# Cutting the dense 32x32 matmul units of a macaron block into halves, spread over more places of TensorE's schedule

## The chip, the cores and the metric

The kernel is written for one Trainium2 chip and runs on one of its cores. The metric is the device time of one execution in microseconds (us), the median of several runs. A core has TensorE (PE; its weight loads are listed as PEld), VectorE (DVE), ScalarE (ACT), GpSimd (POOL) and SyncE (SP), which issues DMAs.

## The reference

All data are float32. x has shape (8, 1024, 256).

```python
x = x + 0.5 * ffn(layernorm(x))
x = x + attn(layernorm(x))
x = x + 0.5 * ffn(layernorm(x))

def ffn(x):                       # recurrent over axis 0 (8 steps), c: [1024, 256]
    step: f, i = sigmoid(x_t wf + c uf + bf), sigmoid(x_t wi + c ui + bi)
          c = f * c + i * tanh(x_t wc + c uc + bc)
    return tanh(x wo + c_final uo + bo)

def attn(x):                      # 16 heads of 16, recurrent over the 1024 tokens
    static = x @ W.T; k = q = rmsnorm(x per head)
    step: S = lam * S; S += beta * k (v - k^T S); o = q^T S      # v = -static
    return layernorm(static + o) * w + b
```

## The kernel before

The 1024 tokens are cut into eight blocks of 128. A block passes the first ffn (8 time steps t), then the preparation of the attention, then the chain of 64 hops (two per 32 tokens) that carries the state S, then the second ffn. One step counter i = 8 b + t orders everything. Blocks b = 0 to 5 run the first ffn alone, with preparation beside it (`first_pe`, `first_act`, `first_dve`; "solo blocks"). From i = 48 the hops run too (`second_pe` and its fellows; "hop blocks"), and from i = 64 the second ffn.

The work of an ffn step on PE is 12 matmuls on x (X) and 12 on c (C), all 128x128 at L445; float32 makes two matmul entries of each in the trace. X does not wait for the step before, C does. The gates are read by ScalarE (L462, L469), the cell is updated by VectorE (L484, L488, L490). At a block's end come four h groups (L512) and cterm (L497), which VectorE reads in `dve_cterm` and `dve_h`.

Preparation for the attention comes in named pieces, which are laid into the steps by hand in the table PERIOD. It gives for each t four parts, and for each piece how many blocks behind the current one it works. The table CLOSE does so for a block's end. In the solo blocks PE walks: half of X, part 0, half of X, part 1, half of C, part 2, half of C, part 3. In the hop blocks it walks, in each step: hop states (L1058), two thirds of C, hop update (L1075), the rest of C, and then four times a quarter of the next step's X followed by a part. ScalarE and VectorE walk the same tables: solo, parts 0 to 2 ahead of the step's gates and part 3 behind; in the hop blocks all behind the gates. At a solo block's end PE walks h 0, CLOSE part 0, h 1, part 1, the transposes of the next block, h 2, part 2, cterm, h 3, part 3. In the hop blocks CLOSE parts 0 and 1 stand together, and so do 2 and 3 after the transposes.

The pieces that the change touches:

- `ta0` to `ta7`: eight units per block, each 64 matmuls in 32x32 tiles (L868, 128 entries in the trace and as many weight loads) into bank 6 or 7. The letters abcd name quarters of 16. The banks' evacuation is done with the quarter d, by ScalarE for even units (L829) and by VectorE for odd ones (L808).
- `g0` to `g3`: Gram matrices of a block, 32 matmuls in 64x32 tiles each (L704), into both banks 6 and 7; evacuated by ScalarE (L753) and then VectorE (L630) with the quarter d.

Others nearby: `gt0`, `gt1` (transposes L839, wait for g3's evacuation), `inv1` to `inv3` (long series on VectorE, L790 and L793), `lt` (transposes L665), `kt` (L684), `tt` (L851), `v` (L675), `km` (masks on the keys).

```python
if name in UNITS and "d" in parts and int(name[2]) % 2 == 1:
```

A piece that lacks the quarter d is thus nothing on the evacuating engines, and a piece that lacks the quarter a takes no new bank.

Of the kernel before, what the change touches and what calls it, by code (L numbers as in the profile page):

```python
# [130 lines left out]
class Bank:  # L131


    def __init__(self, k, ps, sem):
# [1 line left out]


PERIOD = {0: ([], [(2, "g3abcd")], [], [(1, "ln2_late")]),
# [7 lines left out]
CLOSE = ([], [(2, "ta3abcd")], [], [(1, "g2abcd")])  # L146
S_PIECES = (4, 5)
GRAMS = ("g0", "g1", "g2", "g3")
UNITS = tuple(f"ta{m}" for m in range(8))
# [26 lines left out]
def fill_table():  # L176
# [11 lines left out]
    def singles(banks, *keys):  # L188
        for key in keys:
            k = turn.get(banks, 0)  # L190
            put(banks[k % len(banks)], *key)
            turn[banks] = k + 1
# [6 lines left out]
    def four(name, n, js=range(4)):  # L199
        return [(name, n, j) for j in js]  # L200

    def piece(name, n):
        name, parts = unit_of(name)
        if not 0 <= n < NB or (parts and "a" not in parts):
            return
        if name[:2] in ("gt", "tt", "lt", "kt"):
            singles((4, 5), *four(name[:2], n, pair_of(name)))
        elif name == "al":
            singles((4, 5), ("al", n))
        elif name in ("v01", "v23"):  # L210
            singles((4, 5), *four("v", n, (0, 1) if name == "v01" else (2, 3)))
        elif name in GRAMS:
            pairs((6, 7), ("g", n, int(name[1])))
        elif name in UNITS:
            m = int(name[2])
            put(6 + m % 2, "ta", n, m)

    singles((4, 5), *four("fr1", 0))
    for b in range(SOLO):
# [8 lines left out]
        for part in range(4):  # L228
            if part == 2:
                singles((4, 5), *four("fr1", b + 1, (0, 1)))  # L230
            for behind, name in CLOSE[part]:
                piece(name, b - behind)
        singles((4, 5), ("ct1", b))
    for i in range(JOIN, END):
# [10 lines left out]
        if t == TILE - 1:  # L245
            for part in range(4):
                if part == 2 and n + 1 < NB:
                    singles((4, 5), *four(*(("fr1", b + 1) if n + 1 < 0 else ("fr2", n + 1)), (0, 1)))
                for behind, name in CLOSE[part]:
                    piece(name, b - behind)  # L250
# [5 lines left out]
def build(nc, x, weights, cols, rows, lanes, out):  # L256
    ctx = ExitStack()
    with ctx:
# [619 lines left out]
        def pieces(eng, b, names, prep, solve):  # L878

            for behind, name in names:  # L880
                if 0 <= b.n - behind < NB:
                    prep(eng, b.n - behind, name)
                    solve(eng, b.n - behind, name)
# [52 lines left out]
        def first_dve(dve):  # L936
            for b in blocks(SOLO):
                for t in range(8):
# [5 lines left out]
                    pieces(dve, b, PERIOD[t][3], prep_dve, solve_dve)  # L944
                pieces(dve, b, CLOSE[1], prep_dve, solve_dve)
                ff.dve_cterm(dve, b)
# [5 lines left out]
                ff.dve_h(dve, b, 3)  # L952
                pieces(dve, b, CLOSE[3], prep_dve, solve_dve)
                ff.dve_x(dve, b, 2)
# [9 lines left out]
        def first_pe(pe):  # L964
            for b in blocks(SOLO):
# [13 lines left out]
                ff.pe_h(pe, b, 0)  # L979
                pieces(pe, b, CLOSE[0], prep_pe, solve_pe)  # L980
                ff.pe_h(pe, b, 1)
                pieces(pe, b, CLOSE[1], prep_pe, solve_pe)
                ff.pe_front(pe, b.ahead(1), (0, 1))
# [571 lines left out]
```

## Time and profile before

| | |
|---|---|
| median of 3 runs | 1370.87 us (1369.59 to 1371.25) |
| profiled execution | 1371.25 us, span 1369.5 us |
| PE busy | 1263.5 us, 92% |
| PEld busy | 1167.3 us, 85% |
| VectorE busy | 878.1 us, 64% |
| ScalarE busy | 666.4 us, 49% |
| granted TensorE clock, mean | 0.982 |

The span runs from the first to the last instruction of the program. Busy time of PE includes pipelined matmuls whose ends are modelled. "Idle before" is the engine's idle time right before an instruction, with what ended it; "issue" means that nothing the profile shows was waited for. The clock is the share of full speed that was granted to TensorE.

### The profile page before, as it was taken

The page shows a single profiled execution, that of the slowest core. Times are in us where ns is not written, and L with a number is a line of the kernel's source. Part 1 is how long each engine was busy: PE and PEld are TensorE (multiplying, and loading weights), DVE is VectorE, ACT ScalarE, POOL GpSimd, SP SyncE. Part 2 cuts the span into 40 slices and gives each one's busy share as a digit, 9 for nine tenths or more (in the row PEclk, how much of TensorE's full clock was granted, in tenths as well). Part 3 has the DMA queues.
Part 4 walks back from the last instruction along what each step waited for, and adds up shares of the span by engine and source line. Part 5 has one row for each costly group of instructions (what it writes and reads, how often), then busy time and mean ns, then how long its engine had stood idle before and what let it go on. Part 6 is the DMA issues. An engine that isn't in the chain of part 4 may idle for free.

```text
span 1369.5 us, 58093 instructions
## 1 busy us (share of the span) xinstructions
PE 1263.5 (92%) x25763; PEld 1167.3 (85%) x25763; DVE 878.1 (64%) x2147; ACT 666.4 (49%) x1623; POOL 269.5 (20%) x350
## 2 busy tenths in 40 slices
PE   6999999999999999998898899899899999999896
PEld 5989998989989888787777788888789989898886
DVE  3656886868879676577658764953445546464632
ACT  3244444454434535544463555355365756655432
POOL 0113112021311111112503230230130405050500
PEclk9999999999999999999998999999999999999999
DMA  4010201122121223242214223324234233333000
GB/s 146 1 62 32 65 33 66 64 80 73 42 80 50 102 68 92 67 140 66 83 47 162 65 74 117 92 77 138 73 95 150 65 112 102 109 102 108 1 32 31
DMA packets 72378, 108.36 MB, mean 79 GB/s; under 512 B 12352, under 2 KB 49472, under 8 KB 70080
## 3 DMA queue, kind: packets, MB, share of 16 engines
q1 hardware_dynamic: 72128, 104.65, 23.9%
q8 instruction: 203, 3.33, 1.0%
q14 instruction: 47, 0.39, 0.1%
HBM read 53.74 MB, written 50.86 MB: 76 GB/s over the span
## 4 chain that ended last, share of the span: by engine, by line
PE 67%; DVE 18%; ACT 8%; issue 5%; DVEq 0%; ACTq 0%
PE ps L445 37%; PE ps L512 7%; PE ps L868 5%; PE ps L1058 4%; PE ps L1075 3%; ACT gates L462 3%; PE ps L675 3%; ACT zbd L1092 2%; DVE prod L790 2%; DVE inv L793 2%; DVE ln_bn L83 2%; PE ps L405 2%; PE ps L704 1%; DVE hs L526 1%; DVE ffn_rows L537 1%
## 5 line engine op out<-in xcount | busy, mean ns | idle before, releaser
L445 PE MATMUL ps<-cst,wt 128*128 128x128 f32 x2688 | 348.7, 282 | 3.5 <-DVE cst L490 3.4
L445 PEld LDWEIGHTS ps<-cst,wt 128*128 128x128 f32 x2688 | 318.7, 194 | 14.6 <-DVE cst L490 4.1
L445 PE MATMUL ps<-ffn_rows,wt 128*128 128x128 f32 x2304 | 295.7, 281 | 10.8 <-DVE hs L526 4.1
L445 PEld LDWEIGHTS ps<-ffn_rows,wt 128*128 128x128 f32 x2304 | 275.9, 194 | 20.8 <-issue 13.2
L462 ACT ACTIVATE gates<-ps,colv 128x128 f32<-128x128 f32 x448 | 128.0, 369 | 188.7 <-PE ps L445 188.5
L484 DVE TENSOR_TENSOR fc<-gates,cst 128x256 f32<-128x256 f32 x112 | 56.1, 501 | 223.5 <-ACT gates L462 223.5
L1161 POOL TENSOR_TENSOR ffn_rows<-ffn_rows,rowv 128x256 f32<-128x256 f32 x64 | 52.0, 851 | 351.3 <-DMA ffn_rows<-x_scratch 351.3
L1092 ACT ACTIVATE zbd<-ps,mask 32x256 f32<-32x256 f32 x252 | 104.0, 458 | 10.7 <-PE ps L1075 7.6
L868 PE MATMUL ps<-inv_cols,kv 32*32 32x32 f32 x8192 | 88.7, 194 | 18.5 <-issue 16.9
L868 PEld LDWEIGHTS ps<-inv_cols,kv 32*32 32x32 f32 x8192 | 79.2, 104 | 30.5 <-issue 20.9
L445 PE MATMUL ps<-kg_rows,wt 128*128 128x128 f32 x768 | 95.1, 278 | 6.6 <-DVE hs_more L526 3.5
L445 PEld LDWEIGHTS ps<-kg_rows,wt 128*128 128x128 f32 x768 | 89.2, 192 | 10.3 <-issue 5.8
L512 PE MATMUL ps<-wt,ffn_rows 128*128 128x256 f32 x384 | 91.8, 384 | 5.8 <-DVE hs L526 3.0
L1084 ACT COPY e<-ps 128x512 f32<-128x512 f32 x64 | 37.5, 585 | 118.9 <-PE ps L1058 118.9
L1058 PE MATMUL ps<-zbd,xsb 128*32 128x64 f32 x4096 | 86.3, 239 | 7.4 <-issue 7.3
L83 DVE BATCH_NORM_STATS2 ln_bn<-ffn_rows 128x6 f32<-128x256 f32 x256 | 86.6, 411 | 9.2 <-DMA ffn_rows<-x 8.7
L1058 PEld LDWEIGHTS ps<-zbd,xsb 128*32 128x32 f32 x4096 | 75.9, 149 | 19.3 <-issue 14.2
L488 DVE TENSOR_TENSOR ig<-gates 128x256 f32<-128x256 f32 x128 | 61.3, 479 | 44.7 <-ACT gates L469 41.7
L101 POOL TENSOR_SCALAR key_rows<-ffn_rows,ln_stats 128x256 f32<-128x256 f32 x64 | 39.2, 628 | 256.5 <-PE ps L839 207.1
L512 PEld LDWEIGHTS ps<-wt,ffn_rows 128*128 128x128 f32 x384 | 70.0, 190 | 17.5 <-ACT gates L462 4.2
L650 POOL TENSOR_TENSOR kg_rows<-key_rows,g_tok 128x512 f32<-128x512 f32 x32 | 47.2, 1501 | 188.1 <-DVE key_rows L604 188.1
L1099 DVE TENSOR_TENSOR zbd<-ps,mask 64x1024 f32<-64x1024 f32 x63 | 76.2, 1210 | 7.6 <-PE ps L1075 7.6
(123 smaller groups left out, 1793.7 us busy)
## 6 DMA issues: line engine op xcount, KB each, us to landing
xs_scratch<-xs_out SPq DMA_DIRECT2D x32, 512.0 KB, 3.5
xsb<-xs_scratch SPq DMA_DIRECT2D x256, 64.0 KB
ffn_rows<-x SPq DMA_DIRECT2D x32, 256.0 KB, 3.6
x_scratch<-ffn_rows SPq DMA_DIRECT2D x32, 256.0 KB, 2.8
kg_scratch<-kg_rows SPq DMA_DIRECT2D x32, 256.0 KB, 2.8
kgb<-kg_scratch SPq DMA_DIRECT2D x256, 32.0 KB, 2.3
e_scratch<-e SPq DMA_DIRECT2D x256, 32.0 KB
ffn_rows<-e_scratch SPq DMA_DIRECT2D x8, 1024.0 KB
```

Of the source, the lines that this page charges most:

```text
L83: link(dve.bn_stats(stats[:, b, 0:6], src[:, b, :]))
L445: mm = pe.matmul(banks[g][:, col:col + P], wt[:, w, k, m * P:(m + 1) * P], rhs, start=(x in (0, FI)), stop=(k == KT - 1 and (t == 0 or x > ...
L462: a = act.activation(gates[q][:, g, m * P:(m + 1) * P], fi[:, g * D + m * P:g * D + (m + 1) * P], ACT.Sigmoid, bias=bias[:, g, m:m + 1])
L484: a = dve.tensor_tensor(fc, gates[q][:, 0, :], cst, ALU.mult)
L488: dve.tensor_tensor(ig, gates[q][:, 1, :], gates[q][:, 2, :], ALU.mult).then_inc(self.products, 1)
L512: mm = pe.matmul(h_b[j][:, e * D:(e + 1) * D], self.xnT[b.n % len(self.xnT)][:, k, 2 * j + e, :], wt[:, WO, k, :], start=(e == 0 and k == ...
L650: pool.tensor_tensor(kg_rows.rearrange("p (b h d) -> p b h d", h=H, d=HD)[:, 2 * r:2 * r + 2, :, :], key_rows.rearrange("p (b h d) -> p b ...
L868: mm = pe.matmul(dst.ps[32 * c:32 * c + 32, 32 * k:32 * k + 32], kv_of(n)[tok, lane, :], invT[tok, lane, :], start=True, stop=True, skip_g ...
L1058: mm = pe.matmul(E_BANK[32 * g:32 * g + 32, 64 * kk:64 * kk + 64], xs_cols[:, k // C, k % C, C * a:C * a + 2 * C], zbd[:, k, :], start=Tru ...
L1092: act.activation(zbd[rows, C:2 * C, cols], S_BANKS[rows, :, cols], ACT.Copy, scale=mask4[rows, c:c + 1]).then_inc(z_done, 1)
L1099: dve.tensor_tensor(zbd[0:64, 0:C, :].rearrange("p k (c d) -> p k c d", c=SETS), S_BANKS[0:64, :, :].rearrange("p k (c d) -> p k c d", c=S ...
L1161: pool.tensor_tensor(xt[p][:, r, :], xt[p][:, r, :], rowv[:, 2, :], ALU.add).then_inc(post_done, 1)
```

## The change

The two tables PERIOD and CLOSE are rewritten; nothing else is. All units `ta0` to `ta7` and the Gram pieces `g0` and `g2` are given as two halves, ab and cd, in successive parts. The computation is the same, and so is the number of matmuls. The second half of ta1 goes from t = 5 to t = 6, that of ta6 from t = 2 to t = 3, the first half of ta3 and of g2 one part earlier in CLOSE. The evacuations follow the cd halves.

```diff
 PERIOD = {0: ([], [(2, "g3abcd")], [], [(1, "ln2_late")]),
-          1: ([(2, "gt0")], [(3, "ta4abcd"), (1, "lc2")], [], [(2, "gt1"), (2, "inv1"), (1, "apply")]),
-          2: ([(3, "ta5abcd")], [], [(3, "ta6abcd")], [(1, "lt0"), (2, "inv2")]),
-          3: ([(1, "lt1"), (1, "square")], [(3, "ta7abcd")], [(2, "al")], [(1, "v01"), (2, "inv3")]),
+          1: ([(2, "gt0")], [(3, "ta4ab"), (1, "lc2")], [(3, "ta4cd")], [(2, "gt1"), (2, "inv1"), (1, "apply")]),
+          2: ([(3, "ta5ab")], [(3, "ta5cd")], [(3, "ta6ab")], [(1, "lt0"), (2, "inv2")]),
+          3: ([(3, "ta6cd"), (1, "lt1"), (1, "square")], [(3, "ta7ab")], [(3, "ta7cd"), (2, "al")], [(1, "v01"), (2, "inv3")]),
           4: ([(1, "v23"), (1, "sums")], [(1, "rms")], [(2, "tt0")], [(2, "tt1"), (1, "key")]),
-          5: ([(1, "keys")], [(2, "ta0abcd")], [], [(2, "ta1abcd"), (-1, "ln1")]),
-          6: ([(1, "kt0")], [(2, "ta2abcd"), (1, "km0")], [], [(1, "kt1"), (-1, "lc1")]),
-          7: ([(1, "g0abcd"), (-1, "ap0")], [], [(1, "g1abcd"), (-1, "ap1")], [(1, "km1")])}
-CLOSE = ([], [(2, "ta3abcd")], [], [(1, "g2abcd")])
+          5: ([(1, "keys")], [(2, "ta0ab")], [(2, "ta0cd")], [(2, "ta1ab"), (-1, "ln1")]),
+          6: ([(1, "kt0"), (2, "ta1cd")], [(2, "ta2ab"), (1, "km0")], [(2, "ta2cd")], [(1, "kt1"), (-1, "lc1")]),
+          7: ([(1, "g0ab"), (-1, "ap0")], [(1, "g0cd")], [(1, "g1abcd"), (-1, "ap1")], [(1, "km1")])}
+CLOSE = ([(2, "ta3ab")], [(2, "ta3cd")], [(1, "g2ab")], [(1, "g2cd")])
```

## Rows read from the trace of the kernel before

**Rows 1.** The page: busy times, and the instruction queue (packets, MB, share).

```profile
PE 1263.5 (92%) x25763; PEld 1167.3 (85%) x25763; DVE 878.1 (64%) x2147; ACT 666.4 (49%) x1623; POOL 269.5 (20%) x350
...
q8 instruction: 203, 3.33, 1.0%
```

**Rows 2.** Busy time of each engine by stretch, then clock, DMA share, GB/s.

```profile
50.00:474.00 424.00, 407.73 (x7490) 382.24 (x7488) 324.36 (x795) 193.16 (x460) 84.51 (x108) 1.00 0.17 60
474.00:1002.00 528.00, 476.17 (x12452) 431.22 (x12456) 341.02 (x763) 267.32 (x619) 108.74 (x136) 0.95 0.30 92
```

**Rows 3.** Timeline of PE in solo block 5, and the page's group of L868.

```profile
403.41 1.50 PE L445 MATMUL ps<-ffn_rows,wt 128*128 128x128 f32 x12
404.85 1.29 PE L868 MATMUL ps<-inv_cols,kv 32*32 32x32 f32 x128
406.06 1.60 PE L445 MATMUL ps<-ffn_rows,wt 128*128 128x128 f32 x12
...
L868 PE MATMUL ps<-inv_cols,kv 32*32 32x32 f32 x8192 | 88.7, 194 | 18.5 <-issue 16.9 <-DVE key_rows L630 1.2
```

**Rows 4.** Timeline of PE over the start of solo block 5.

```profile
388.15 2.94 PE L445 MATMUL ps<-ffn_rows,wt 128*128 128x128 f32 x24
...
396.02 0.69 PE L839 MATMUL ps<-ident,key_rows 128*128 128x128 f32 x4 [1.43 <-DVE key_rows L630]
```

**Rows 5.** Timeline of VectorE over the end of solo block 4.

```profile
375.44 0.88 DVE L630 SCALAR_TENSOR_TENSOR key_rows<-ps,mask,key_rows 128x256 f32<-128x256 f32 x2 [1.84 <-ACT key_rows L753]
...
385.45 0.42 DVE L520 TENSOR_TENSOR cterm<-ps,rowv 128x256 f32<-128x256 f32 x1 [2.85 <-PE ps L497]
...
392.43 2.71 DVE L83 BATCH_NORM_STATS2 ln_bn<-ffn_rows 128x6 f32<-128x256 f32 x8
395.06 0.86 DVE L630 SCALAR_TENSOR_TENSOR key_rows<-ps,mask,key_rows 128x256 f32<-128x256 f32 x2
```

**Rows 6.** Timeline of PE around g0 and g1, solo block 4 and block 6.

```profile
373.75 1.15 PE L704 MATMUL ps<-key_half,key_cols 64*32 64x128 f32 x64 [0.23 <-DVE key_rows L630]
...
571.35 1.99 PE L512 MATMUL ps<-wt,ffn_rows 128*128 128x256 f32 x8
```

**Rows 7.** The groups of the two hop matmuls, by line and form.

```profile
L1058 PE MATMUL ps<-zbd,xsb 128*32 128x64 f32 x4096 | 86.3, 239 | 7.4 <-issue 7.3
...
L1075 PE MATMUL ps<-e,kgb 32*64 32x64 f32 x4032 | 73.9, 220 | 3.3 <-issue 2.7 <-ACT e L1084 0.2
```

**Rows 8.** Timeline of PE, stalls in the hop blocks and what follows them.

```profile
501.36 0.27 PE L868 MATMUL ps<-inv_cols,kv 32*32 32x32 f32 x9 [0.27 <-issue]
...
620.83 0.62 PE L868 MATMUL ps<-inv_cols,kv 32*32 32x32 f32 x49 [2.78 <-issue]
...
633.32 1.94 PE L665 MATMUL ps<-ident,key_rows 128*128 128x128 f32 x8 [2.72 <-DVE zbd L1099]
...
673.24 0.38 PE L868 MATMUL ps<-inv_cols,kv 32*32 32x32 f32 x21 [0.88 <-issue]
673.55 1.83 PE L1058 MATMUL ps<-zbd,xsb 128*32 128x64 f32 x64
...
732.43 2.93 PE L445 MATMUL ps<-ffn_rows,wt 128*128 128x128 f32 x12
...
919.35 0.46 PE L1058 MATMUL ps<-zbd,xsb 128*32 128x64 f32 x12 [0.57 <-issue]
...
955.62 1.22 PE L1058 MATMUL ps<-zbd,xsb 128*32 128x64 f32 x64 [1.15 <-issue]
...
971.56 0.85 PE L868 MATMUL ps<-inv_cols,kv 32*32 32x32 f32 x43 [3.38 <-issue]
```

**Rows 9.** Busy time by stretch, columns as in rows 2.

```profile
608.20:631.20 23.00, 19.62 (x601) 17.95 (x599) 21.98 (x40) 9.79 (x25) 12.36 (x16) 0.93 0.34 106
673.50:678.20 4.70, 4.70 (x94) 4.37 (x83) 0.75 (x1) 0.59 (x1) 0.00 (x0) 0.64 0.11 26
```

**Rows 10.** Timeline of VectorE at the end of t=1, block 8.

```profile
735.84 1.29 DVE L774 TENSOR_TENSOR inv<-ps,mt 128x512 f32<-128x512 f32 x2 [2.69 <-PE ps L839]
```

## The prediction, made before the change was run

> **What bounds the kernel now.** First the busy table of the page [rows 1]: TensorE is busy 92% of the span, the next engine 64%. Its busy time includes pipelined matmuls, so I then cut the span into the stretches between which the program changes its manner [rows 2]. Up to 474 us (solo blocks 0 to 5) PE is busy 96% of 424 us at a granted clock of 1.00. There a microsecond more of matmul work is a microsecond more of time, unless it falls in one of the few waits. From 474 to 1002 us, where the recurrent hops run beside the rest, PE is busy 90% and the clock is 0.95. The edited pieces end at about 984 us, so nothing after 1002 us changes. Then I asked the groups what ended PE's idle time [rows 3, 7]. Before the 32x32 matmuls of L868 PE idles 18.5 us, 16.9 of it "issue": no semaphore is awaited, the instructions are not there. L1058 adds 7.3 us and L1075 2.7 us of the same, 26.9 us in all. A unit of L868 is 128 matmul and 128 weight-load instructions in 1.3 us, far denser than the 24 of twelve L445 matmuls in 1.5 us. So I read the stalls as instruction supply falling behind two dense units in a row. The edit thins these bursts, and puts more changes between kinds of matmul into PE's stream. The two sides must be summed.
>
> **Price of one more piece.** In a solo block a whole unit stands between L445 matmuls [rows 3]. Pitch of L445: 24 matmuls after a dense unit take 2.94 us, 12 take 1.60, so (2.94 - 1.60) / 12 = 0.112 us. From the start of the twelve at 403.41 their pitches end at 404.75; L868 starts at 404.85, 0.10 late. From there to the next L445 is 1.21 us, and those twelve take 1.60 instead of 1.50, 0.10 more. The unit costs 0.10 + 1.21 + 0.10 = 1.41 us. Inside, 1.29 us of busy less the 0.19 mean of one matmul is 1.10 us for 127 pitches. So 1.41 - 1.10 = 0.31 us belongs to entering and leaving, and I pay it again for each cut. The bounds: 0, if it shrinks with the unit, and 0.41, if the lost overlap of the ends (1.29 + 1.60 - the 2.81 from start to end, about 0.1) is lost too. I take 0.31 since the page rows show the delays at the two edges.
> The Trainium skill (TensorEngine Tiling (Array Packing), Key Properties) says that changing the tiling mode drains TensorE, while changing the tile within a mode does not. That speaks for a price by the edge, and against this edit. If the price went by the matmul instead, the cuts would cost 0.
>
> **Solo blocks, up to 474 us.** Unit pieces ta0 to ta3 of the block two back run in blocks 2 to 5 (16), ta4 to ta7 of three back in blocks 3 to 5 (12): 28 cuts x 0.31 = **8.7 us**. In CLOSE, g2's first half moves ahead of the cterm matmul. VectorE's chain starts at cterm (385.45) and runs without a real pause through h, x and the statistics (2.71 us at 392.43) to the g3 evacuation at 395.06 [rows 5]; PE waits for that, 1.43 us, before the transposes gt0 at 396.02 [rows 4]. So whatever delays cterm delays gt0, and what follows cterm is absorbed in the wait. A whole gram takes 1.15 us busy [rows 6], with the edges (0.10 on the way in, 0.10 on the way out, less 0.07 of overlap) some 1.29; half is (1.29 - 0.31) / 2 + 0.31 = 0.80. Five blocks hold g2: **4.0 us** (0 if the chain has slack). The second half of g0 now runs 12 L445 matmuls later, so its evacuation has less cover before g1. At present g1 waits 0.23 us on VectorE [rows 6]. From the end of that gram (373.75 + 1.15) to the end of its second evacuation (375.44 + 0.88) is 1.4 us [rows 5, 6]. The cover left is twelve matmuls, 1.34 us, about 0.1 short; VectorE itself was the late one before. I take 0.15 x 5 = **0.8 us**. Bound: the full 1.3 us each, 6.5. What changes order for evacuations (ta1 on VectorE, ta6 on ScalarE go one step later) has other pieces between it and the banks' next use and costs nothing; if that cover were gone it would be one evacuation, 0.75 us, each time. Solo sum **+13.5 us**.
>
> **Hop blocks, 474 to 1002 us, costs.** 32 units are cut there (ta3 is not: its halves are adjacent, as are g2's). Six (ta5, ta6 of blocks 7 to 9) lie where VectorE sets the pace: from 608.2 to 631.2 it is busy 22.0 of 23 us [rows 9], and PE waits 2.72 us for its zbd before the transposes at 633.32 [rows 8]. Three (ta4 to ta6 of block 10) only use up part of a supply stall. The other 23 cost 23 x 0.31 = **7.1 us**. They include ta4 ahead of gt1, for which VectorE waits 2.69 us in block 8 [rows 10]. g0: free in blocks 7 and 8, where ScalarE's normalisation is the late one; in block 6 nothing is waited now, and the cover between g0 and g1 falls from 1.99 us [rows 6] to half of it, against the 1.4 us of the evacuation and its handing on: with the late start, **0.9 us**.
>
> **Hop blocks, gains.** Of the 26.9 us of "issue", 8.7 us (2.78 before 620.83 [rows 8], and three more at t=2 and t=3 of blocks 8 and 9) lie under VectorE's busy stretch: worth nothing, the wait at 633.32 only grows. 7.0 us lie in block 10, in four stalls from 955.62 to 971.56 [rows 8]. 3.5 us lie at places whose burst isn't thinned. There remain eight stalls, 7.7 us, the first before 501.36 and the last before 919.35 [rows 8]: 0.27, 1.19, 1.87, 0.88, 1.35, 0.82, 0.75 and 0.57. At t=5 the burst shrinks by 128 instructions (half of ta1 goes to t=6), at t=2 too (half of ta6 goes to t=3), and at t=1 ta4 is spread over more time. Take 673.24: the unit stopped 21 matmuls (42 instructions) short, while 128 now come later. The supply would be in time. I count all **7.7 us**. After four of these PE runs slower: after 673.24 the granted clock is 0.64 over 4.7 us [rows 9], part of it at 1.2 instead of 2.4 GHz, with L1058 at 1.83 us where 1.22 is usual [rows 8]. 4.7 x 0.36 = 1.7 us at most; I take 1.5. Likewise 1.4, 1.2 and 1.3 us (at 732.43 twelve L445 take 2.93 for the 1.60 of [rows 3]): **5.4 us**. In block 10 the first two stalls fall on a unit and a hop whose order stays; of the 3.38 us before 971.56 the thinner burst takes 1.5, of the 0.85 some 0.8: **2.3 us**. Sum of gains 15.4 us.
> On supply the Trainium skill (Runtime: NRT & Kernel Launch, Instruction fetch mechanics) says that instructions arrive in blocks of 256 and that the fetch is mostly hidden. The trace has the block size (203 packets of 3.33 MB together, for 51.5 thousand matmuls and loads [rows 1]), but not the hiding: 26.9 us are idle. By the page there is no stall to remove, and the edit would cost its whole 21.5 us.
>
> **Sum.** 13.5 + 7.1 + 0.9 - 15.4 = +6.1 us. The profiled execution took 1371.25 us (span 1369.5), 0.4 over the median of 1370.87. So 1371.25 + 6.1 = 1377.35; I say **1377.3 us**.
>
> **Rivals.**
> 1. The stalls are late packets, not dense bursts: they stay. For it: in block 10 PE waited 3.38 us at one point, and 1.15 us after a single unit. Against: 17 of the 26.9 us stand inside L868 itself, and the solo blocks, with their thinner stream, have 0.3 us of them. Only the costs count, less some 3 us of cuts that fall into these waits: 13.5 + 8.0 - 3 = +18.5, 1390 us.
> 2. The other side: the two edges cost far less for short units, as loads overlap the drain. For it: L868 and L445 matmuls overlap by their ends in every row. Then 51 cuts x 0.31 = 15.8 us fall away: 6.1 - 15.8 = -9.7, 1361.5 us. It decides at 6.1 / 51 = 0.12 less, a price of 0.19 us a cut.
> 3. VectorE's cover over blocks 7 to 9 is thinner than I read, and its 8.7 us of stalls count: 6.1 - 8.7 = -2.6, 1368.7 us. For it: VectorE idled 2.69 us for gt1 in block 8, so a faster PE moves its chain too. Against: 22.0 busy of 23. Its near relative, cterm's chain with slack, gives 6.1 - 4.0 = +2.1, 1373.4.
> 4. The g0 halves uncover the evacuation fully and clock drops follow: +6.5 + 1 = 1384.
>
> **Numbers.** 0.2% is 2.7 us, about what a measurement of this kernel tells from none. Forecast 0.49 (own range 1374 to 1383), rival 1 0.14, rival 2 0.10, rival 3 with its relative 0.16, rival 4 0.11. Slower: forecast, 1, 4, less the forecast's own low edge: 0.73. Within 0.2%: most of rival 3: 0.15. Faster: rival 2 and a little of 3: 0.12. Range 1366 to 1389: it reaches from most of 3 to nearly all of 1.
>
> **What would show each step.** In the new profile L868 at about 64 x 2 entries of 0.75 us, L445 twelves between them at 1.60; starts of solo blocks 3 to 5 longer apart by 3.4 us (8 x 0.31 + 0.80 + 0.15); the wait before gt0 grown by 0.5 us with cterm 0.8 later. L868's "issue" idle down from 16.9 to under 6 us, clock from 474 to 1002 us above 0.95, the wait for zbd in blocks 7 and 8 longer. I am wrong if solo blocks keep their length (price of a cut), if "issue" stays above 20 us (supply), or if blocks 7 to 9 shrink by their stalls (cover).

## The result and the profile after

| | before | after |
|---|---|---|
| median | 1370.23 us (4 runs, 1365.95 to 1371.25) | 1389.88 us (4 runs, 1383.11 to 1394.92) |
| ratio after / before | | 1.0157, 95% interval 1.0127 to 1.0188 |
| profiled span | 1369.5 us | 1388.8 us |
| granted clock, mean | 0.982 | 0.975 |

The change makes the kernel slower by about 20 us. The forecast was 1377.3 us with a range up to 1389: the direction is right, the size is not, and the median lies 0.9 us above the range. Ratios here and below leave out runs in the chip's slower state; there was one such run (1384.27 us, among the 12 of the hop part alone).

Where the 19.3 us of the two profiled executions lie is read in three cuts. First the solo blocks, by the cterm matmuls (L497) that close blocks 0, 3, 4 and 5. In the timeline of PE before:

```profile
70.93 1.03 PE L497 MATMUL ps<-wt,cst 128*128 128x256 f32 x4
...
300.97 1.03 PE L497 MATMUL ps<-wt,cst 128*128 128x256 f32 x4
...
384.39 1.03 PE L497 MATMUL ps<-wt,cst 128*128 128x256 f32 x4
...
467.77 1.03 PE L497 MATMUL ps<-wt,cst 128*128 128x256 f32 x4
```

and after:

```profile
68.13 1.03 PE L497 MATMUL ps<-wt,cst 128*128 128x256 f32 x4
...
306.29 1.13 PE L497 MATMUL ps<-wt,cst 128*128 128x256 f32 x4
...
392.95 1.13 PE L497 MATMUL ps<-wt,cst 128*128 128x256 f32 x4
...
481.25 1.13 PE L497 MATMUL ps<-wt,cst 128*128 128x256 f32 x4
```

From block 0's cterm to block 5's it was 396.84 us and is now 413.12: **+16.3**. Block 0's came 2.8 us earlier after, which is chance: in the 14 traces of this study it lies between 68.1 and 72.6 us, whatever the tables say. From cterm to cterm the traces agree better: the nine others with the old tables in the solo blocks have 396.2 to 397.6 us. Second the hop stretch, from the first recorded hop of block 6, t=1, to that of block 11, t=0, and the places inside it that changed most. Before (columns as in rows 2; the whole stretch, then block 7 t=2 and 3, block 7 t=6, block 8 t=2 and 3, block 10 t=2):

```profile
481.70:1020.42 538.72, 487.19 (x12681) 441.08 (x12680) 344.06 (x780) 275.02 (x639) 111.98 (x140) 0.96 0.30 92
608.43:642.72 34.29, 28.79 (x771) 26.38 (x770) 30.99 (x72) 13.72 (x30) 12.36 (x16) 0.90 0.26 80
...
673.55:686.58 13.03, 12.85 (x328) 12.00 (x321) 6.88 (x24) 7.27 (x16) 0.00 (x0) 0.87 0.28 85
...
736.18:769.58 33.40, 29.07 (x771) 26.54 (x770) 30.98 (x72) 13.62 (x30) 11.63 (x16) 0.90 0.23 68
955.62:973.92 18.30, 12.41 (x433) 11.26 (x432) 8.12 (x15) 4.70 (x12) 4.01 (x6) 0.91 0.44 146
```

After, the same places:

```profile
495.28:1039.87 544.59, 499.22 (x12682) 446.95 (x12681) 343.43 (x780) 275.48 (x639) 112.71 (x140) 0.95 0.29 91
620.84:659.29 38.45, 31.98 (x771) 28.77 (x770) 30.86 (x72) 13.58 (x30) 12.21 (x16) 0.82 0.24 70
...
689.59:707.26 17.67, 15.43 (x392) 13.77 (x384) 10.26 (x36) 8.53 (x17) 0.00 (x0) 0.85 0.20 62
754.36:790.33 35.97, 31.14 (x770) 28.11 (x769) 30.91 (x72) 13.60 (x30) 12.36 (x16) 0.86 0.25 79
982.19:992.81 10.62, 10.62 (x369) 9.76 (x369) 5.35 (x9) 4.00 (x11) 0.00 (x0) 1.00 0.63 176
```

The stretch takes 544.6 instead of 538.7 us: **+5.9**, where the prediction has 8.0 - 15.4 = -7.4. One pair of executions does not settle the size: the same stretch with the old tables took 533.1, 533.7 and 540.1 us in three traces of the experiments below. The rest after it is as long as before (348.9 for 349.0). So 16.3 - 2.8 + 5.9 is the 19.3, within rounding. Inside the stretch single steps changed by more, both ways: block 10, t=2 became 7.7 us shorter, blocks 7 and 8 became 4.2 and 2.6 us longer at t=2 and 3, and block 7, t=6 became 4.6 us longer. VectorE and ScalarE are no busier in blocks 7 and 8 at t=2 and 3; the clock is lower.

Third the groups, against [rows 1, 3, 7]:

```profile
PE 1288.5 (93%) x25763; PEld 1177.2 (85%) x25763; DVE 874.5 (63%) x2147; ACT 666.3 (48%) x1623; POOL 270.5 (19%) x350
...
L868 PE MATMUL ps<-inv_cols,kv 32*32 32x32 f32 x8192 | 100.1, 196 | 8.4 <-issue 7.0 <-DVE key_rows L630 1.2
...
L1058 PE MATMUL ps<-zbd,xsb 128*32 128x64 f32 x4096 | 83.9, 235 | 4.3 <-issue 4.2
...
L1075 PE MATMUL ps<-e,kgb 32*64 32x64 f32 x4032 | 73.6, 220 | 3.1 <-issue 2.3 <-ACT e L1084 0.7
```

"issue" fell from 26.9 to 13.5 us, with the same number of matmuls. PE is busy 25 us longer. The idle time was halved and the kernel still lost: what was saved in stalls came back as longer units, longer waits and a slower clock.

The price of a cut can be read directly, in solo block 5 as in [rows 3], and the wait at its start, as in [rows 4]:

```profile
404.68 1.74 PE L839 MATMUL ps<-ident,key_rows 128*128 128x128 f32 x8 [1.90 <-DVE key_rows L630]
...
413.95 1.50 PE L445 MATMUL ps<-ffn_rows,wt 128*128 128x128 f32 x12
415.38 0.75 PE L868 MATMUL ps<-inv_cols,kv 32*32 32x32 f32 x64
416.07 1.60 PE L445 MATMUL ps<-ffn_rows,wt 128*128 128x128 f32 x12
```

From one L445 to the next it is 2.12 us; less twelve pitches of 0.112 and plus the 0.10 by which the second twelve are longer, a half unit costs 0.88 us. Two are 1.76, against 1.41 for the whole: 0.35 us a cut. That is not the price everywhere. Some whole units ran slower inside than the 1.29 us of [rows 3]. One is ta4 of block 4, in the kernel before:

```profile
315.01 1.63 PE L868 MATMUL ps<-inv_cols,kv 32*32 32x32 f32 x128
```

and its first half, in the trace of the experiment with g2 whole:

```profile
317.86 0.75 PE L868 MATMUL ps<-inv_cols,kv 32*32 32x32 f32 x64
```

From the L445 ahead of ta4 to the transposes of gt1 it is 5.77 us in both: this cut cost nothing.

The wait before gt0 is 1.90 instead of 1.43 us. And the transposes behind it take 1.74 us instead of 1.14: the clock fell. The window behind the wait:

```profile
404.80:408.20 3.40, 3.40 (x18) 3.40 (x19) 3.16 (x16) 0.00 (x0) 0.00 (x0) 0.53 0.42 154
```

At 0.53, nearly all of the 3.4 us run at 1.2 instead of 2.4 GHz. This happened in solo blocks 2 and 5, and not in 3 and 4, whose wait is as long, and it is so in all three traces in which g2 is cut in the solo blocks.

The same thing, larger, stands in block 7 at t=3. Before, behind the row at 633.32 in [rows 8]:

```profile
635.05 1.41 PE L445 MATMUL ps<-ffn_rows,wt 128*128 128x128 f32 x6
...
639.17 3.62 PE L675 MATMUL ps<-wt,key_cols 128*128 128x256 f32 x16
```

and after:

```profile
645.62 1.94 PE L665 MATMUL ps<-ident,key_rows 128*128 128x128 f32 x8 [6.03 <-DVE zbd L1099]
647.35 1.49 PE L445 MATMUL ps<-ffn_rows,wt 128*128 128x128 f32 x6
...
653.91 5.45 PE L675 MATMUL ps<-wt,key_cols 128*128 128x256 f32 x16
...
643.90:657.60 13.70, 11.98 (x164) 10.71 (x165) 8.81 (x34) 3.27 (x5) 0.00 (x0) 0.50 0.03 8
```

The wait for zbd grew from 2.72 to 6.03 us, and for 13.7 us, from its last part on, the clock is at half. The wait of 2.72 us already had slow matmuls behind it: the transposes took 1.94 us before too, and the first six L445 1.41, where 0.83 is usual. But the v matmuls (L675), a few us later, took 3.62 and now take 5.45. VectorE's chain, from the first read of gt1's result (L774) to zbd, took 631.97 - 608.29 = 23.68 us before and takes 23.77 now:

```profile
620.49 1.29 DVE L774 TENSOR_TENSOR inv<-ps,mt 128x512 f32<-128x512 f32 x2
...
644.26 1.21 DVE L1099 TENSOR_TENSOR zbd<-ps,mask 64x1024 f32<-64x1024 f32 x1
```

So the cover is as the prediction read it. What the longer wait did to the clock is what it left out. In block 8 the stalls at t=2 did not go (2.4 us, 3.1 before). Last, t=6 of block 7, where before no stall stood:

```profile
691.48 0.59 PE L1058 MATMUL ps<-zbd,xsb 128*32 128x64 f32 x22 [0.93 <-issue]
...
701.48 0.25 PE L868 MATMUL ps<-inv_cols,kv 32*32 32x32 f32 x4 [1.14 <-issue]
```

### The profile page after: what moved, and what is told of

Read it like the earlier page. It is cut to its first block, busy times and chain, and to the rows that moved or that the text cites. A ratio compares the mean times of both kernels' runs of the same rounds, so it can differ in the third digit from the quotient of the medians.

```text
span 1388.8 us, 58093 instructions
## 1 busy us (share of the span) xinstructions
PE 1288.5 (93%) x25763; PEld 1177.2 (85%) x25763; DVE 874.5 (63%) x2147; ACT 666.3 (48%) x1623; POOL 270.5 (19%) x350
## 4 chain that ended last, share of the span: by engine, by line
PE 70%; DVE 17%; ACT 6%; issue 4%; DVEq 0%; ACTq 0%
PE ps L445 39%; PE ps L512 7%; PE ps L868 5%; PE ps L1058 4%; PE ps L1075 4%; PE ps L675 3%; ACT gates L462 2%; DVE prod L790 2%; DVE inv L793 2%; PE ps L704 2%; DVE ln_bn L83 2%; PE ps L405 2%; ACT zbd L1092 2%; DVE hs L526 1%; PE ps L684 1%
## 5 line engine op out<-in xcount | busy, mean ns | idle before, releaser
L445 PE MATMUL ps<-cst,wt 128*128 128x128 f32 x2688 | 350.7, 282 | 4.3 <-DVE cst L490 3.4
L445 PEld LDWEIGHTS ps<-cst,wt 128*128 128x128 f32 x2688 | 317.8, 193 | 16.6 <-DVE cst L490 4.3
L445 PE MATMUL ps<-ffn_rows,wt 128*128 128x128 f32 x2304 | 304.8, 284 | 11.3 <-DVE hs L526 4.5
L445 PEld LDWEIGHTS ps<-ffn_rows,wt 128*128 128x128 f32 x2304 | 280.7, 196 | 22.1 <-issue 12.2
L484 DVE TENSOR_TENSOR fc<-gates,cst 128x256 f32<-128x256 f32 x112 | 52.9, 472 | 235.1 <-ACT gates L462 235.1
L868 PEld LDWEIGHTS ps<-inv_cols,kv 32*32 32x32 f32 x8192 | 84.9, 107 | 28.2 <-issue 13.7
L868 PE MATMUL ps<-inv_cols,kv 32*32 32x32 f32 x8192 | 100.1, 196 | 8.4 <-issue 7.0
L445 PE MATMUL ps<-kg_rows,wt 128*128 128x128 f32 x768 | 97.4, 280 | 6.5 <-DVE hs_more L526 3.5
L445 PEld LDWEIGHTS ps<-kg_rows,wt 128*128 128x128 f32 x768 | 90.3, 193 | 10.6 <-issue 5.8
L1058 PE MATMUL ps<-zbd,xsb 128*32 128x64 f32 x4096 | 83.9, 235 | 4.3 <-issue 4.2
L1058 PEld LDWEIGHTS ps<-zbd,xsb 128*32 128x32 f32 x4096 | 73.8, 148 | 16.3 <-issue 11.2
```

The source lines that it names most:

```text
L445: mm = pe.matmul(banks[g][:, col:col + P], wt[:, w, k, m * P:(m + 1) * P], rhs, start=(x in (0, FI)), stop=(k == KT - 1 and (t == 0 or x > ...
L484: a = dve.tensor_tensor(fc, gates[q][:, 0, :], cst, ALU.mult)
L868: mm = pe.matmul(dst.ps[32 * c:32 * c + 32, 32 * k:32 * k + 32], kv_of(n)[tok, lane, :], invT[tok, lane, :], start=True, stop=True, skip_g ...
L1058: mm = pe.matmul(E_BANK[32 * g:32 * g + 32, 64 * kk:64 * kk + 64], xs_cols[:, k // C, k % C, C * a:C * a + 2 * C], zbd[:, k, :], start=Tru ...
```

## The experiments

For the experiments the tables are split: the solo blocks read SOLO_PERIOD and SOLO_CLOSE, blocks from 6 on read PERIOD and CLOSE, so that each part of the change can be made alone. "New" is the changed table, "old" the one of before; in the kernels both solo tables stand on one line. All ratios are to the kernel before on the same chip, run alongside, with 95% intervals. Its median was 1368.49 us beside the first four experiments here (29 runs, 1357.9 to 1377.8), 1367.55 beside those with filled waits and the one with g2 whole, 1366.40 beside the uneven cut, t=5 to 7 and the moved ta6, and 1362.51 beside the last. So ratios are compared, and times only within such a group. A trace shows one execution.

**Solo part alone.**

```diff
-                for behind, name in PERIOD[t][part]:
+                for behind, name in SOLO_PERIOD[t][part]:
```

> New tables in the solo blocks 0 to 5 only, the old ones in the hop blocks. Theory A (a cut costs by the edge, 0.345 us as the trace of the changed kernel has it, and half of g2 before cterm costs 0.8 us a block): 28 x 0.345 + 5 x 0.8 + 0.8 = +14 us, start of block 6's hops about 13.6 us later, the rest of the kernel unchanged. Rival B (cuts are free where PE alone sets the pace, and the whole loss comes from the hop blocks): 0 us.

Measured: 1383.75 us (6 runs), ratio 1.0109 (1.0073 to 1.0145), +14.9 us. The stretch from block 0's cterm to block 5's is 483.11 - 70.14 = 412.97 us, as with the whole change.

**Hop part alone.** SOLO_PERIOD old, PERIOD and CLOSE new.

```diff
-SOLO_CLOSE = ([(2, "ta3ab")], [(2, "ta3cd")], [(1, "g2ab")], [(1, "g2cd")])
+SOLO_CLOSE = ([], [(2, "ta3abcd")], [], [(1, "g2abcd")])
```

and so for SOLO_PERIOD.

> Old tables in the solo blocks, new ones in the hop blocks. Theory A (the supply stalls at t=1 and t=2 go, but new ones come at t=6 and PE's longer wait at t=3 lowers its clock): +6 us. The forecast as made (stalls go, nothing comes in their place): -7 us. Rival B (all of the loss is here): +19 us.

Measured: 1374.94 us (12 runs), ratio 1.0041 (1.0010 to 1.0071), +5.6 us. The prediction's -7.4 is excluded. The two parts, 14.9 and 5.6 us, add up to 20.5; the ratio of the whole change makes 21.5. Block 7, t=3 is as in the whole change:

```profile
618.47:644.87 26.40, 20.44 (x394) 18.19 (x394) 19.42 (x52) 8.55 (x18) 5.49 (x7) 0.74 0.11 31
```

**Hop part, t=1 to 3 alone.** Steps 5 to 7 and CLOSE old.

```diff
-          5: ([(1, "keys")], [(2, "ta0ab")], [(2, "ta0cd")], [(2, "ta1ab"), (-1, "ln1")]),
+          5: ([(1, "keys")], [(2, "ta0abcd")], [], [(2, "ta1abcd"), (-1, "ln1")]),
...
-CLOSE = ([(2, "ta3ab")], [(2, "ta3cd")], [(1, "g2ab")], [(1, "g2cd")])
+CLOSE = ([], [(2, "ta3abcd")], [], [(1, "g2abcd")])
```

> Old tables everywhere but for t = 1, 2 and 3 of the hop blocks, which are cut as in the change. Theory A (t=1 to 3 gain in blocks 6, 8 and 10 and lose some 4 us to the clock in block 7; the loss of the hop blocks is in t=5 to 7): -3 to -8 us against the kernel before. Rival C (the longer wait at t=3 is what costs): +3 us or more.

Measured: 1365.27 us (12 runs), ratio 0.9984 (0.9955 to 1.0014). Block 10, t=2 keeps its gain (11.68 us instead of 18.30) and block 7, t=3 its loss (25.8 us instead of 19.2, the wait 5.8, the clock 0.74). Steps 2 and 3 of block 7 together take 38.2 us, 34.3 before. No difference to the kernel before is shown.

**ta1 whole at t=5 again.** I held that its second half, moved to t=6, causes the new stalls there.

```diff
-          5: ([(1, "keys")], [(2, "ta0ab")], [(2, "ta0cd")], [(2, "ta1ab"), (-1, "ln1")]),
-          6: ([(1, "kt0"), (2, "ta1cd")], [(2, "ta2ab"), (1, "km0")], [(2, "ta2cd")], [(1, "kt1"), (-1, "lc1")]),
+          5: ([(1, "keys")], [(2, "ta0ab")], [(2, "ta0cd")], [(2, "ta1abcd"), (-1, "ln1")]),
+          6: ([(1, "kt0")], [(2, "ta2ab"), (1, "km0")], [(2, "ta2cd")], [(1, "kt1"), (-1, "lc1")]),
```

> As the one with the new tables in the hop blocks only, but ta1 stays one unit at t=5, so that t=6 gets no 128 instructions more. Theory A (it is ta1's second half that makes the stalls of t=6): stalls of t=6 in blocks 7 and 8 gone with the low clock after them, some 6 us less than the kernel with new tables in all hop blocks, 0 us against before. Rival C (t=6 stalls because ta2 is cut, or by chance): no difference between the two.

Measured: 1373.52 us (12 runs), ratio 1.0039 (1.0008 to 1.0070): no different from the hop part alone. In the timeline of PE in block 7 the stalls do what the theory says: t=6 has none now. But t=5 has one again, and PE is slow behind it (L1058 in 1.94 us, usually 1.22), and the 6 us that the theory wants did not come:

```profile
674.43 0.54 PE L868 MATMUL ps<-inv_cols,kv 32*32 32x32 f32 x21 [1.21 <-issue]
674.90 1.94 PE L1058 MATMUL ps<-zbd,xsb 128*32 128x64 f32 x64
```

In block 7 the stall moved by a step and cost the same: t=5 and 6 together take 26.9 us, with ta1 cut (hop part alone) 27.1. In block 8 they take 25.9 and 29.0 us.

**The long wait filled.** Hop part as above; before lt1, in the wait for zbd, PE gets six matmuls in block 7 and one in block 8 whose result nobody reads. They go into a bank that is free at that time.

```diff
+        WARM_LT, WARM_TT = {6: 6, 7: 1}, {}
...
+                    warm_pe(pe, WARM_LT.get(n, 0), "ta", n - 2, 7)
```

with

```python
for _ in range(count):
    pe.matmul(bank[k].ps, ident, wt[:, WF].rearrange("p k d -> p (k d)"), start=True, stop=True,
              skip_group_check=True)
```

> New tables in the hop blocks only, and while PE waits for zbd at t=3 it runs matmuls whose result nobody reads (six of 128x512 in block 7, one in block 8, some 0.9 us each) into bank 7. Theory A (the wait itself costs nothing, since VectorE sets it; what costs is the low clock that follows a wait of 6 us): t=3 of block 7 goes from 26.4 to about 22.5 us at a clock near 1, t=4 and t=5 lose their 0.9, in all 4 to 5 us less than without these matmuls, about +1 us against before. Rival D (PE's work after the wait is slow for another reason, the clock only goes along): no gain, or up to 5 us more for the added work.

Measured: 1364.90 us (12 runs), ratio 0.9980 (0.9956 to 1.0004), against 1.0041 without. More work on PE, and about 8 us less time. In block 7, t=3 (the window, and the place of the wait in the timeline of PE; L661 are the added matmuls, L676 is what L665 was):

```profile
623.28:644.28 21.00, 20.41 (x405) 15.79 (x405) 19.40 (x52) 8.45 (x18) 5.46 (x7) 1.00 0.13 39
...
629.95 5.42 PE L661 MATMUL ps<-wt,ident 128*128 128x512 f32 x12
635.96 1.06 PE L676 MATMUL ps<-ident,key_rows 128*128 128x128 f32 x8 [0.59 <-DVE zbd L1112]
636.86 0.83 PE L445 MATMUL ps<-ffn_rows,wt 128*128 128x128 f32 x6
...
640.74 3.62 PE L686 MATMUL ps<-wt,key_cols 128*128 128x256 f32 x16
```

21.0 instead of 26.4 us, the clock 1.00 instead of 0.74; L445 is back at 0.83 and the v matmuls at 3.62. Steps 2 and 3 of block 7 together take 33.2 us, without the added matmuls 38.6, before 34.3. In the four traces with t=1 to 3 new and the wait left idle they take 37.2 to 38.6 us, in the three with it filled 33.1 to 33.2. This shows that the clock, not the wait as such, made the loss of these steps.

**t=1 to 3 new, and the waits filled at t=3 and t=4.** The other wait filled is that at t=4 of blocks 7 and 8, 3.2 us in the kernel before.

```diff
-        WARM_LT, WARM_TT = {6: 6, 7: 1}, {}
+        WARM_LT, WARM_TT = {6: 6, 7: 1}, {5: 3, 6: 3}
```

> New tables for t = 1 to 3 of the hop blocks only, with the unread matmuls at t=3 and, in blocks 7 and 8, three more in the wait of 3.2 us before the last tt transposes at t=4. Theory A: 4 us off at t=3 of block 7 and 1.5 us off at t=5 of blocks 7 and 8, so some 7 us less than the same tables without them, -9 us against before, the fastest of all. Rival D: no gain.

Measured: 1361.39 us (12 runs), ratio **0.9959 (0.9940 to 0.9979)**. This version beats both kernels. Block 7, t=3:

```profile
618.14:638.70 20.56, 20.41 (x406) 15.79 (x406) 18.97 (x50) 8.43 (x17) 5.03 (x6) 1.00 0.15 38
```

and t=5 of block 7 takes 11.15 us at a clock of 1.00 instead of 13.82 at 0.88. Block 8, whose t=5 to 7 is old here, has stalls at t=6, which takes 15.59 us (11.83 in the kernel before). Its timeline of PE:

```profile
791.34 0.65 PE L1071 MATMUL ps<-zbd,xsb 128*32 128x64 f32 x13 [1.74 <-issue]
```

**The kernel before with its waits filled.** Old tables throughout; two matmuls at t=3 of block 7, three at t=4 of 7 and 8.

```diff
+        WARM_LT, WARM_TT = {6: 2}, {5: 3, 6: 3}
```

> The kernel before, with two unread matmuls in the wait at t=3 of block 7 and three in the waits at t=4 of blocks 7 and 8. Theory A: t=5 of blocks 7 and 8 at full clock, 1.5 us each, t=3 of block 7 some 1.5 us: -3 to -5 us. Rival D: 0 or slower.

Measured: 1364.98 us (12 runs), ratio 0.9987 (0.9970 to 1.0004). Block 7, t=5 fell from 12.91 to 11.33 us, block 8's from 12.49 to 11.44. So of the 0.41% filling alone gives 0.13%, at most 0.30% by its interval. The version with the cuts at t=1 to 3 ran on the same chip, and its median is 3.6 us lower: the rest comes with these cuts.

**Solo part with g2 whole behind cterm.**

```diff
-SOLO_CLOSE = ([(2, "ta3ab")], [(2, "ta3cd")], [(1, "g2ab")], [(1, "g2cd")])
+SOLO_CLOSE = ([(2, "ta3ab")], [(2, "ta3cd")], [], [(1, "g2abcd")])
```

> New tables in the solo blocks only, but g2 stays whole behind cterm. Theory A (half of g2 ahead of cterm delays VectorE's chain to gt0 and nothing after cterm counts): each of the five block ends 0.8 us shorter than with the new tables, the wait before gt0 back at about 1.4 us, 4.0 us less in all up to block 6. Rival E (the chain has slack, the cut of g2 costs only its 0.3 us): 1.6 us less or nothing.

One run, 1380.75 us. The timeline of PE, the cterms of blocks 0, 3, 4 and 5 and the wait before gt0:

```profile
69.70 1.03 PE L497 MATMUL ps<-wt,cst 128*128 128x256 f32 x4
...
303.82 1.03 PE L497 MATMUL ps<-wt,cst 128*128 128x256 f32 x4
...
389.65 1.03 PE L497 MATMUL ps<-wt,cst 128*128 128x256 f32 x4
...
401.28 1.14 PE L839 MATMUL ps<-ident,key_rows 128*128 128x128 f32 x8 [1.43 <-DVE key_rows L630]
...
475.68 1.03 PE L497 MATMUL ps<-wt,cst 128*128 128x256 f32 x4
```

Block 4 takes 85.83 us, 0.80 less than with the solo part alone (86.63); block 5 takes 86.03 instead of 88.32, 2.29 less. The wait is back at 1.43 us, the transposes at 1.14: no clock drop. From block 0 to block 5 it is 405.98 us. That splits the 16.1 us that the solo part adds here (412.97 - 396.84): 9.1 are cuts and g0, 7.0 are g2, of which 3.9 is its half gram ahead of cterm (0.69 us in block 1, 0.80 in 3 and 4) and some 3.1 are the two clock drops. In block 1 g0 is the only piece still cut: it takes 67.76 us for 67.23 before, so g0 costs 0.53 there, 0.17 of it waiting before g1. If that held in all five blocks, the 28 unit cuts would cost 0.23 us each; if g0 cost nothing elsewhere, 0.31.

**Solo units cut 16 to 48 instead of 32 to 32.**

```diff
-          2: ([(3, "ta5ab")], [(3, "ta5cd")], [(3, "ta6ab")], [(1, "lt0"), (2, "inv2")]),
+          2: ([(3, "ta5a")], [(3, "ta5bcd")], [(3, "ta6a")], [(1, "lt0"), (2, "inv2")]),
```

and so for all eight units.

> New tables in the solo blocks only, with every unit cut after its first quarter instead of in the middle (16 and 48 matmuls). Theory A (the price is the edges'): blocks 3 and 4 as long as with halves, 86.6 us from cterm to cterm. Rival G (the price grows with the smaller piece, or halves suit the evacuation): over 0.5 us of difference per block.

One run, 1383.07 us. Blocks 3 and 4 take 86.35 and 86.94 us, with halves 86.62 and 86.63: the mean is the same. The price does not depend on where the unit is cut, as a price of the two edges would not.

**Hop part, t=5 to 7 and CLOSE alone.**

```diff
-          2: ([(3, "ta5ab")], [(3, "ta5cd")], [(3, "ta6ab")], [(1, "lt0"), (2, "inv2")]),
+          2: ([(3, "ta5abcd")], [], [(3, "ta6abcd")], [(1, "lt0"), (2, "inv2")]),
```

and so for t=1 and t=3.

> Old tables everywhere but for t = 5, 6, 7 and the block's end in the hop blocks. Theory A (here the cuts cost their edge, 12 x 0.345 = 4.1 us, and g0's evacuation 1.1 us in block 6, and the supply stalls only move from t=5 to t=6): +5 to +8 us against before. The forecast as made (four stalls of t=5 go with the low clock after them, nothing comes): -3 us.

Measured: 1367.29 us (12 runs), ratio 1.0006 (0.9985 to 1.0027). Neither the gain that the prediction gives this part nor the 0.6% by which the hop part alone exceeds its t=1 to 3. In its trace block 7 has no stall at t=5 and these at t=6:

```profile
676.01 0.58 PE L1058 MATMUL ps<-zbd,xsb 128*32 128x64 f32 x22 [0.35 <-issue]
...
685.72 0.25 PE L868 MATMUL ps<-inv_cols,kv 32*32 32x32 f32 x4 [0.87 <-issue]
```

**ta6 moved whole to t=3, waits filled.** It takes the burst at t=2 away without any cut.

```diff
-          2: ([(3, "ta5abcd")], [], [(3, "ta6abcd")], [(1, "lt0"), (2, "inv2")]),
-          3: ([(1, "lt1"), (1, "square")], [(3, "ta7abcd")], [(2, "al")], [(1, "v01"), (2, "inv3")]),
+          2: ([(3, "ta5abcd")], [], [], [(1, "lt0"), (2, "inv2")]),
+          3: ([(3, "ta6abcd"), (1, "lt1"), (1, "square")], [(3, "ta7abcd")], [(2, "al")], [(1, "v01"), (2, "inv3")]),
...
+        WARM_LT, WARM_TT = {6: 5}, {5: 3, 6: 3}
```

> The kernel before with one move and no cut: in the hop blocks the whole of ta6 goes from t=2 to t=3, ahead of the transposes that wait for zbd; with five unread matmuls in that wait in block 7 and three at t=4 of blocks 7 and 8. Theory A (the stalls of t=2 come from two units close together, and are rid of without paying for a cut): stalls of t=2 gone or under 1 us in blocks 6, 7 and 10, -6 to -10 us against before. Rival F (only smaller pieces help the supply): t=3 takes the stalls over, -3 us like the kernel before with unread matmuls.

Measured: 1367.35 us (12 runs), ratio 1.0008 (0.9987 to 1.0030), no gain. The stalls at t=2 are gone (block 8: 10.29 instead of 16.86 us), and t=3 took them (23.75 instead of 16.53). Timeline of PE there:

```profile
742.58 0.94 PE L1071 MATMUL ps<-zbd,xsb 128*32 128x64 f32 x45 [1.30 <-issue]
...
750.18 0.32 PE L881 MATMUL ps<-inv_cols,kv 32*32 32x32 f32 x13 [0.73 <-issue]
755.16 1.94 PE L676 MATMUL ps<-ident,key_rows 128*128 128x128 f32 x8 [4.67 <-DVE zbd L1112]
```

**The whole hop part with both waits filled.** The hop part is new at all t.

```diff
-        WARM_LT, WARM_TT = {6: 6, 7: 1}, {}
+        WARM_LT, WARM_TT = {6: 6, 7: 1}, {5: 3, 6: 3}
```

> New tables in all hop blocks, with unread matmuls both in the waits at t=3 (six in block 7, one in block 8) and in those at t=4 (three each in blocks 7 and 8). t=1 to 3 alone and t=5 to 7 alone each made no difference, together they cost 0.4%. Theory A (together they cost because the low clock after t=3 runs on into steps that the cuts lengthen): with the clock kept up the cuts of t=5 to 7 cost no more than they did alone, so the time is within 0.2% of the 0.41% below before that t=1 to 3 with these matmuls had. Rival H (the cuts of t=5 to 7 cost 5 us or more beside those of t=1 to 3, whatever the clock does, by price and moved stalls): 0 to 0.1% below before at best.

Measured: 1363.44 us (12 runs), ratio 1.0003 (0.9980 to 1.0026). No gain over the kernel before is shown, and by the ratios it is some 0.4% above the version that leaves t=5 to 7 old. This comparison is weaker than the others: the two ran on different chips, beside which the kernel before had medians 5 us apart, and their own medians, 1363.44 and 1361.39 us, are only 2 us apart.

## Why the prediction missed

**Price of a cut: about right.** 0.31 us forecast, 0.35 read at the edges of one unit, nothing for one that ran slowly when whole, and 0.23 to 0.31 in the mean over the 28 solo cuts. The uneven cut shows that it goes by the number of pieces and not by their size. That fits what the Trainium skill (TensorEngine Tiling (Array Packing), Key Properties) says of changing the tiling mode; the trace has the price and not the drain. Rival 2, cuts for nothing, fell.

**Solo sum: +13.5 forecast, +16.3 measured between cterms.** The cuts with g0 measure 9.1 (forecast 8.7 + 0.8), the five half grams ahead of cterm 3.9 (forecast 4.0), and the chain through cterm is as told: put back behind it, the gram gives its 0.80 us a block. The 9.1 agrees in part by luck: the sum has only the late evacuation of g0, 0.15 us (0.17 in block 1), and no cut price for it, while the unit cuts were in the mean at or below its 0.31. Missing is that the wait before gt0, longer by the forecast 0.5 us, drops the clock in two of four places, 3.4 us each at half speed: some 3.1 us. The executed start happened to be 2.8 us earlier, so that the forecast sum looks exact at the first hop (13.6 us later) and is not.

**Hop blocks, costs: not measured.** No run has the cuts without the thinning, so the 8 us are neither shown nor refuted.

**Hop blocks, gains: the step that failed.** Two clauses of it.

The first is "worth nothing, the wait at 633.32 only grows". In block 7 the wait grew from 2.72 to 6.03 us, under a chain of unchanged length, and was no longer free: the clock fell to half for 13.7 us. Steps 2 and 3 of blocks 7 and 8 became 6.7 us longer together where I had about nothing. The 4.2 us of block 7 came again in every trace with these tables and the wait left idle. Block 8, whose stalls did not go, is less certain: 36.0 and 37.7 us in two of these four traces, and in the other two 33.3 and 33.4, as before. With the wait filled the step fell from 26.4 to 21.0 us, and the kernel by 0.6%. Rival 3 asked whether VectorE's cover was thinner than I read. It was not: the stalls under it were worth nothing, and taking them away cost time.

The second is "I count all 7.7 us" with 5.4 us of clock behind them. Supply stalls did become fewer, "issue" 26.9 to 13.5 us, so rival 1 is wrong in its mechanism, and that its 1390 us is where the time came out is luck. But I took each stall as belonging to its place. In the changed kernel t=6 of blocks 7 and 8 has stalls of 0.93 and 1.14, 0.61 and 0.77 us and lower clocks, and these steps took 4.65 and 4.89 us longer. In block 7 the cut of ta1 does it: all five traces with it have stalls at t=6 (1.2 to 2.1 us) and none at t=5, all nine without it have them at t=5 (0.3 to 1.4 us) and none at t=6. In block 8 that is not shown, since three traces with the old t=5 to 7 have 1.7 to 2.0 us of stalls at t=6 as well. Two experiments show that stalls move: ta1 whole puts that of block 7 back to t=5, and ta6 moved puts those of t=2 into t=3.

At t=1 to 3 outside the covered steps the gains did come. Block 6, t=2 takes 11.5 to 11.6 us and has no stall in all seven traces with these steps new, 13.3 to 15.2 us in the six with them old. Block 8, t=1 takes 12.1 to 12.8 us for 12.8 to 14.9. Block 10, t=1 to 3 fell from 39.9 to 32.1 us in the two profiled executions, 7.8 less, where I gave 2.3; but the executions spread widely, 31.7 to 38.2 us in seven traces with these steps new and 35.0 to 39.9 in six with them old, and the means are some 3.5 us apart. So the gains of 15.4 failed at the covered steps and at t=5 to 7, and not in the idea that thinner bursts stall less.

On supply, the Trainium skill (Runtime: NRT & Kernel Launch, Instruction fetch mechanics) says "mostly hidden". That leaves room for the 26.9 and 13.5 us of "issue" in some 1370 and 1389 us, but not for the prediction's reading of it that there is nothing to remove. That these idle times are instruction fetch is inferred from their moving with the bursts; the profile names no cause.

**What stays open.** The cuts at t=5 to 7 cost nothing alone (+0.06%, within 0.2%), where the prediction has a gain, and 0.6% beside those of t=1 to 3; with filled waits it is 0.4% by ratios from two chips. The intervals are 0.2 to 0.3% wide to either side, and stalls fall at other steps from one execution to the next. That each part shifts where the packets of instructions arrive for the next fits this, but no run isolates it. Why a wait of 1.9 us drops the clock at some places and not at others isn't settled either.

## What to carry to other kernels

Price a longer wait on TensorE twice: once as the wait, and once as the clock behind it. Where another engine sets the end, removing stalls of TensorE ahead of it can make the steps longer (34.3 to 38.5 us), and unread matmuls in the wait can win that back (0.6% of the kernel here). Cutting a dense unit of small tiles cost 0.23 to 0.31 us in the mean; what thinning a burst saves has to be looked for at the next dense burst too, where the stall may turn up again. Compare stretches between like instructions far from the start: the first 70 us alone vary by over 4 us here. And read a step from several traces before its change is believed: block 10 at t=1 to 3 varied by 5 to 6 us between executions with the same steps.

## What the runs showed of the hardware that was not expected

- A wait of 1.43 us left the granted clock at 1.00 in all four solo places; one of 1.90 us was followed by 3.4 us at 0.53 in solo block 5, and by a like drop in block 2, but in neither 3 nor 4, the same in three traces; in one of 6.03 us the clock fell before its end and stayed at 0.50 for 13.7 us.
- Fewer idle microseconds with more time: "issue" 13.4 us less, the kernel 20 us longer.
- Units of 128 small matmuls that took 1.29 us in most places took up to 1.63 us in block 4, with no idle time listed; their halves took 0.75 us each.
- Adding six unread matmuls of 512 columns (5.4 us of PE) shortened a step of 26.4 us to 21.0.
